# An expert's inner normalisation taken one expert ahead and turned outside TensorE

### Which function is being tuned?

```python
x = x + _layernorm(_L0_ffn_ref(_layernorm(x), ...))

def _L0_ffn_ref(x, ...):                       # x is already normalised once
    x_attn = _layernorm(x_flat, ln_g, ln_b) @ attn_w + attn_b + x_flat
    g = x_attn.reshape(2, E, tpe, Dx)          # two halves, eight experts, 256 rows, D = 256
    h = gelu(einsum('metd,edf->metf', g, w1) + b1)     # DFF = 1024
    y = einsum('metf,efd->metd', h, w2) + b2
    out = gelu(y @ next_w + next_b)
```

### Which lines change?

For experts 2 to 7, `inner` is issued at the end of the expert two before (behind `y_high`), the rows go to a DRAM tensor and come back in four loads, VectorE transposes the blocks into `xa` at f = 2, and ScalarE and VectorE read `xa` in place of the two PSUM banks. `turned(e + 1, 0)` moves from behind `gelu_out` at f = 3 to f = 2; `x4_turned(e + 1, 1)` moves to f = 4. TensorE no longer transposes for these experts. In `down_last`, the low-part products and the end of output half 0 come later in the same twelve matmuls. In the first batch of the attention layer, GpSimd's `shortcut(0)` waits until `o_lo` is written.

```diff
+        def by_blocks(e):
+            return not (isinstance(e, int) and e < 2)
+        def turned_tile(e, k):
+            return xa[:, k, :] if by_blocks(e) else turn_bank(e, k)[:, :]
+        inners_v = inners.rearrange("(t p) d -> p t d", p=P)
+        inners_q = inners.rearrange("(m r) (j c) -> j r m c", r=Q, j=NQD)
...
+            def store_l5(e):
+                wait_apart(sp, (x0_loaded, 16), (l5_ready, e + 1))
+                sp.dma_start(inners_v, l5[:, :, :]).then_inc(l5_stored, 16)
+            def load_l5(e):
+                wait_apart(sp, (x0_loaded, 16), (l5_stored, 16 * (e - 1)))
+                for j in range(NQD):
+                    sp.dma_start(l5[Q * j:Q * (j + 1), :, :].rearrange("r t (i c) -> r (t i) c", c=2 * Q),
+                                 inners_q[j]).then_inc(l5_loaded, 16)
...
             with sp.Fori(2, NX - 2) as e:
...
                 store_ratio(e + 2)
+                store_l5(e + 2)
+                load_l5(e + 2)
                 store(e - 1)
...
                     if is_first(b):
+                        pool.wait_ge(o_ready, KE)
                         shortcut(b)
...
             def inner(e):
...
+                    into, source = l5[:, t, :], xf[:, t, :]
+                    if by_blocks(e):
+                        into, source = grouped(into), plain(source)
...
                     if f == 2:
-                        if not last:
+                        if first:
                             inner(e + 1)
                         w2_high(e, 3)
...
                     if f == 3 and not first:
                         gelu_out(e - 1)
+                    if f == (3 if first else 2) and not last:
+                        turned(e + 1, 0)
                     if f == 3 and not last:
-                        turned(e + 1, 0)
                         turned(e + 1, 1)
...
                 if not last:
                     w1_high(e + 1, 1)
                     y_high(e, 1)
+                if ahead:
+                    inner(e + 2)
...
+            def turn_blocks(e, k):
+                dve.wait_ge(l5_loaded, 16 * NQD * (e - 1))
+                dve.wait_ge(xa_ready, 2 * e)
+                nc.vector.transpose(xa[:, k, :].rearrange("p (m r) -> p m r", r=Q), blocks(l5, k)
+                                    ).then_inc(l5_turned, 1)
...
+                    if f == 2 and not first and not last:
+                        turn_blocks(e + 1, 0)
+                        turn_blocks(e + 1, 1)
                     if f == 2 and not first:
                         w1_low(e, 3)
...
+                    if f == 3 and not first and not last:
+                        l5_low(e + 1, 0)
                     if f == 3 and not first:
                         gstats(e - 1)
-                    if f == 3 and not last:
-                        l5_low(e + 1, 0)
+                    if f == 3 and not first and not last:
                         l5_low(e + 1, 1)
                         x4_turned(e + 1, 0)
...
+                    if f == (3 if first else 4) and not last:
                         x4_turned(e + 1, 1)
...
                 if not last:
+                    y_low(e, 1)
                     w1_low(e + 1, 1)
-                    y_low(e, 1)
...
+            def down_last(e):
+                f, g = KF - 2, KF - 1
...
+                down_high(f, 0)
...
+                down_low(f, 0, False)
...
+                down_high(g, 0)
+                down_high(f, 1)
+                down_low(f, 1, False).then_inc(down_done, 1)
...
+                down_low(g, 0, True).then_inc(y_done, 1)
+                down_high(g, 1)
+                down_low(g, 1, True).then_inc(down_done, 1)
...
-                    if f == 3 and not last:
-                        if first:
-                            pe.wait_ge(a_ready, 4 * B)
+                    if f == 3 and first:
+                        pe.wait_ge(a_ready, 4 * B)
                         turn(e + 1, 0)
                         turn(e + 1, 1)
```

More of the change, by code:

```diff
@@ L80, in program @@
     ratios = nc.dram_tensor("ratios", [HALF], f32, kind="Internal").ap()
+    inners = nc.dram_tensor("inners_dram", [HALF, H], f32, kind="Internal").ap()
     hats = nc.dram_tensor("hats_dram", [T, H], f32, kind="Internal").ap()
@@ L358, in program @@
         l5_ready = sem("l5_ready")
+        l5_stored = sem("l5_stored")
+        l5_loaded = sem("l5_loaded")
+        l5_turned = sem("l5_turned")
         etr_done = sem("etr_done")
@@ L511, in _ @@
             store_half(1)
+            store_l5(2)
+            load_l5(2)
             load_ratio(2)
@@ L517, in _ @@
             store_ratio(3)
+            store_l5(3)
+            load_l5(3)
             store(0)
@@ L1030, in inner @@
                 act.wait_ge(e4_ready, e + 1)
-                act.wait_ge(etr_done, 2 * e)
+                if by_blocks(e) and not (isinstance(e, int) and e == 2):
+                    act.wait_ge(l5_turned, 2 * e - 4)
+                else:
+                    act.wait_ge(etr_done, 2 * e)
                 if is_first(e):
@@ L1034, in inner @@
                 for t in range(TH):
-                    last = nc.scalar.activation(l5[:, t, :], xf[:, t, :], ACT.Identity, bias=e6[:, t, :],
-                                                scale=e4[:, t, :])
+                    into, source = l5[:, t, :], xf[:, t, :]
+                    if by_blocks(e):
+                        into, source = grouped(into), plain(source)
+                    last = nc.scalar.activation(into, source, ACT.Identity, bias=e6[:, t, :], scale=e4[:, t, :])
                 last.then_inc(l5_ready, 1)
             def turned(e, k):
-                act.wait_ge(etr_done, 2 * e + k + 1)
+                if by_blocks(e):
+                    act.wait_ge(l5_turned, 2 * e + k - 3)
+                else:
+                    act.wait_ge(etr_done, 2 * e + k + 1)
                 act.wait_ge(attn_done, 2 * e)
@@ L1048, in turned @@
                 gain, shift = col[:, C_FG + k:C_FG + k + 1], col[:, C_FB + k:C_FB + k + 1]
-                nc.scalar.activation(l5_hi[:, k, :], turn_bank(e, k)[:, :], ACT.Identity, bias=shift, scale=gain)
-                nc.scalar.activation(l5T[:, k, :], turn_bank(e, k)[:, :], ACT.Identity, bias=shift, scale=gain
+                nc.scalar.activation(l5_hi[:, k, :], turned_tile(e, k), ACT.Identity, bias=shift, scale=gain)
+                nc.scalar.activation(l5T[:, k, :], turned_tile(e, k), ACT.Identity, bias=shift, scale=gain
                                      ).then_inc(l5_staged, 1)
@@ L1530, in x4_turned @@
                 nc.vector.tensor_tensor(xa[:, k, :].rearrange("d (t p) -> d t p", p=P),
-                                        turn_bank(e, k)[:, :].rearrange("d (t p) -> d t p", p=P),
+                                        turned_tile(e, k).rearrange("d (t p) -> d t p", p=P),
                                         ratio_row[:, :].rearrange("d (p t) -> d t p", t=TH), ALU.mult
@@ L1610, in expert @@
                                                        ).then_inc(nb_split, 1)
+                    if f == 3 and not first and not last:
+                        l5_low(e + 1, 0)
                     if f == 3 and not first:
                         gstats(e - 1)
-                    if f == 3 and not last:
-                        l5_low(e + 1, 0)
+                    if f == 3 and not first and not last:
                         l5_low(e + 1, 1)
                         x4_turned(e + 1, 0)
+                    if f == 3 and first:
+                        l5_low(e + 1, 0)
+                        x4_turned(e + 1, 0)
+                        l5_low(e + 1, 1)
+                    if f == (3 if first else 4) and not last:
                         x4_turned(e + 1, 1)
@@ L1953, in down, with down_high, down_low @@
                 last.then_inc(down_done, 1)
-            def down_last(e, d):
+            def down_high(f, d):
                 ds = slice(d * P, (d + 1) * P)
[L1958 to L1967, removed]
+                nc.tensor.matmul(Y[d][:, :], w2_lo[:, f, ds], h_hi[:, f % HR, :], start=False, stop=False)
+                nc.tensor.matmul(Y[d][:, :], w2_hi[:, f, ds], h_hi[:, f % HR, :], start=False, stop=False)
+            def down_low(f, d, stop):
+                return nc.tensor.matmul(Y[d][:, :], w2_hi[:, f, d * P:(d + 1) * P], h_lo[:, f % HR, :],
+                                        start=False, stop=stop)
+            def down_last(e):
+                f, g = KF - 2, KF - 1
+                pe.wait_ge(w2_ready, NQ * e + NQ)
+                pe.wait_ge(h_hi_ready, KF * e + f + 1)
+                down_high(f, 0)
+                pe.wait_ge(h_ready, KF * e + f + 1)
+                down_low(f, 0, False)
+                pe.wait_ge(h_hi_ready, KF * e + g + 1)
+                down_high(g, 0)
+                down_high(f, 1)
+                down_low(f, 1, False).then_inc(down_done, 1)
+                pe.wait_ge(h_ready, KF * e + g + 1)
```

(6 more changed lines are left out.)

### Where does the old version spend its time?

How to read it: one execution, slowest core, us unless ns; L and a number is a source line. 1 busy time by engine, 2 the same in 40 slices (tenths; PEclk the granted TensorE clock), 3 DMA queues, 4 the chain that set the end, 5 groups by cost and what they waited for, 6 DMA issues and landing times.

```text
span 616.5 us, 9627 instructions
## 1 busy us (share of the span) xinstructions
PE 603.9 (98%) x2960; PEld 505.6 (82%) x2960; DVE 492.0 (80%) x912; ACT 386.6 (63%) x669; POOL 298.7 (48%) x355
## 2 busy tenths in 40 slices
PE   8999999999999999999999999999999999999995
PEld 7777788878888878888878888888888888888884
DVE  6879987888977878887978778887786869696865
ACT  5883555683546582546584325768687887869663
POOL 5871904874205874215874020863727464464331
PEclk9999999999999999999999999999999999999998
DMA  7202322002322012422015105235361626346203
GB/s 271 61 1 69 104 68 70 0 26 78 104 68 69 2 35 68 120 51 68 0 36 169 53 0 171 91 100 189 100 204 52 204 63 193 109 148 202 90 0 103
DMA packets 58018, 55.61 MB, mean 90 GB/s; under 512 B 16128, under 2 KB 53760, under 8 KB 57984
## 3 DMA queue, kind: packets, MB, share of 16 engines
q1 hardware_dynamic: 57280, 54.26, 28.0%
q10 hardware_dynamic: 704, 0.93, 0.5%
HBM read 43.24 MB, written 11.94 MB: 90 GB/s over the span
## 4 chain that ended last, share of the span: by engine, by line
PE 86%; DVE 5%; POOL 4%; ACT 3%; issue 2%; DMA 1%; DVEq 0%; SPq 0%; ACTq 0%; POOLq 0%
PE A L61 15%; PE A L62 14%; PE A L63 14%; PE W L61 9%; PE W L63 9%; PE W L62 9%; PE A L1948 4%; PE A L1952 4%; PE A L1947 4%; PE W L1975 1%; PE W L1972 1%; PE W L1971 1%; PE W L1910 1%; DVE o_lo L1271 1%; DMA xin<-in_x 1%
## 5 line engine op out<-in xcount | busy, mean ns | idle before, releaser
L892 ACT ACTIVATE kn_hi<-W 128x512 fp32r<-128x512 f32 x64 | 38.0, 594 | 108.8 <-DVE W L1366 107.4
L61 PE MATMUL A<-kn_hi,v_lo 128*128 128x512 f32 x256 | 100.0, 391 | 0.0
L63 PE MATMUL A<-kn_hi,v_hi 128*128 128x512 f32 x256 | 99.8, 390 | 0.0
L62 PE MATMUL A<-kn_lo,v_hi 128*128 128x512 f32 x256 | 99.7, 390 | 0.0
L1549 DVE TENSOR_TENSOR h_lo<-h,h_hi 128x512 fp32r<-128x512 f32 x64 | 47.9, 758 | 37.4 <-ACT h L1065 37.4
L1064 ACT ACTIVATE h_hi<-A,b1c 128x512 fp32r<-128x512 f32 x64 | 44.3, 692 | 34.9 <-PE A L63 28.0
L745 POOL TENSOR_TENSOR w_lo<-w_raw,w_hi 128x512 fp32r<-128x512 f32 x32 | 46.3, 1452 | 36.3 <-ACT w_hi L1091 36.3
L61 PEld LDWEIGHTS A<-kn_hi,v_lo 128*128 128x128 f32 x256 | 48.1, 188 | 10.7 <-issue 0.6
L63 PEld LDWEIGHTS A<-kn_hi,v_hi 128*128 128x128 f32 x256 | 48.1, 188 | 10.2
L62 PEld LDWEIGHTS A<-kn_lo,v_hi 128*128 128x128 f32 x256 | 48.1, 188 | 10.1
L1361 DVE SCALAR_TENSOR_TENSOR kt<-W,bias 128x512 f32<-128x512 f32 x64 | 43.8, 684 | 13.1 <-PE W L63 12.8
(11 more groups left out here) (250 smaller groups left out, 1746.4 us busy)
## 6 DMA issues: line engine op xcount, KB each, us to landing
w_raw<-in_w SPq DMA_DIRECT2D x16, 1024.0 KB, 7.5
xres<-in_x SPq DMA_DIRECT2D x8, 512.0 KB, 3.5
x_dram<-xres SPq DMA_DIRECT2D x8, 512.0 KB, 3.0
xf<-x_dram SPq DMA_DIRECT2D x16, 256.0 KB, 2.8
xr<-x_dram SPq DMA_DIRECT2D x16, 256.0 KB, 8.7
out<-xr SPq DMA_DIRECT2D x14, 256.0 KB, 2.5
xin<-in_x SPq DMA_DIRECT2D x3, 1024.0 KB, 5.3
hats_dram<-xhat SPq DMA_DIRECT2D x6, 512.0 KB, 2.9
```

Source lines behind the costliest of these rows:

```text
L61: nc.tensor.matmul(out, w_lo, x_hi, start=start, stop=False)
L62: nc.tensor.matmul(out, w_hi, x_lo, start=False, stop=False)
L63: return nc.tensor.matmul(out, w_hi, x_hi, start=False, stop=stop)
```

### How long did it take before?

| what | value |
|---|---|
| time, median of 3 runs | 619.66 us (618.61 to 619.67) |
| the profiled execution | 618.3 us, span 616.5 us, granted clock 0.997 |
| busy, share of the span | PE 603.9 us (98%), DVE 492.0 us (80%), ACT 386.6 us (63%), POOL 298.7 us (48%) |
| `inner` of an expert, ACT, four instructions | 2.07 us |
| a block transpose of 128x512 on DVE | 0.69 us (median) |
| the quarter loads back from DRAM (`load_hats`), issue to landing | 3.1 us (median) |
| TensorE idle before the first batch's output product, until DVE's `o_lo` | 0.89 us |
| four `o_lo` there, while POOL runs `shortcut(0)` (7.41 us) | 4.68 us |

### What was expected?

The prediction took TensorE to set the time in the experts. It added 3.0 us for six experts to 619.66 us and took off 0.9 us for the first batch: about 621.8 us, range 617.0 to 624.6.

### What happened to the run time?

Run time went up by 1.3%.

The changed kernel takes 626.84 us (median of 4 runs, 625.82 to 628.08); the kernel before, in the same rounds, 619.48 us. The ratio is 1.0127, with a 95% interval of 1.0115 to 1.0139: slower by 7.4 us.

What follows compares the result with a forecast made beforehand.

Steps and rivals of the forecast that it cites:

- Which way and by what chain: In the experts: ScalarE must wait for the DRAM trip at step 2, then TensorE in steps 5 and 6; a net loss.
- The size of the wait: In the experts, TensorE waiting in steps 5 and 6: about 1.35 us an expert, a net loss of 0.5 us.
- SBUF is read faster: ScalarE reads SBUF much faster than PSUM: each expert gains 0.5 us, about 615.8 us; faster by over 0.2% had chance 0.24.
- the one taken as a model: DRAM trip: 3.0 us from store to first load, fourth load issued 1.4 us later, landing after 3.1 us, at 478.8.
- What the transposes give back: On TensorE in the experts: the eight transposes cost 0.87 us an expert, 5.2 us over the six that lose them.
- The order of w2's last products: In `down_last`: no wait to remove, `y_high` 1 moves from 468.21 to about 468.6, last expert may lose 0.1 us.
- GpSimd's wait in the first batch: In the attention layer's first batch: moving GpSimd's sums behind `o_lo` should give back TensorE's 0.89 us wait.
- The rival of a trip that lands a microsecond sooner: Trip about a microsecond shorter than the attention layer's: each expert gains 0.5 us, about 615.8 us; faster by over 0.2%: 0.24.

### Why was the prediction right in its mechanism and wrong in its size?

The main cause of the loss is a wait. The normalised rows are stored only when an expert has ended, since `inner` stands behind its `y_high`; they land about 10 us later, in step 2 of the expert that follows. VectorE and ScalarE, which take their work in order, stand there until then, so the outputs of step 3 come late and TensorE waits twice an expert. With the whole trip kept but nobody waiting for it, the kernel took 614.15 us instead of 626.84: the wait costs 12.7 us, 2.1 us an expert, and the transfers as such nothing that shows (without them it took 614.09 us). An earlier place for `inner` was not tried.

- **Which way and by what chain: right.** The prediction said that removing the transposes saves less than the wait for the trip costs, with TensorE waiting in steps 5 and 6. The trace of after shows those two waits in each of the six experts, 9.8 us of listed idle time in all, and lists none in front of their other steps.
- **The size of the wait, put at 1.35 us an expert, was the step that failed.** The prediction set it against 0.87 us saved and came to a loss of 3 us over six experts; 626.84 less 619.48 and the 1.5 us gained in the attention layer is a loss of 8.9 us. The wait is 2.1 us an expert. Three things make the difference. First, the chain was summed from durations, without the gaps between engines: from the start of `y_high` 1 to the end of `hidden` 4 it takes 17.54 us in the fifth of the six experts (529.92 to 547.46 us in the trace) and was estimated as 17.05 us. Of the 0.49 us between them, 0.33 us had passed when the transposes began. The work from `turned` 0 to `hidden` 4 takes 6.27 us, not 6.11, since the two `turned` take 0.71 us an instruction from SBUF where they took 0.66 us from PSUM; the prediction had held it possible that SBUF is read faster. Second, each wait has a tail: the second matmul after it starts 0.34 us behind the first, not 0.23 us, 0.2 us an expert, which the prediction did not count. Third, the first two trips of the six were longer than the one taken as a model: in the first, 3.87 us passed between the store and the first load instead of 3.0; in the second, the four loads took 2.77 us to issue instead of 1.9. Read from the starts of matmuls, TensorE lost 2.9 and 2.6 us in those two experts and 1.8 to 2.1 us in each of the other four. The sum of the prediction had also been rounded up on its way: its own terms give 485.55 us for `hidden` 4 and a wait of 1.19 us, which would have been farther off.
- **What the transposes give back, put at 0.87 us an expert: right where they stood, but not all of it was kept.** Where nobody waits for the trip, TensorE goes from the start of `up` 3 to that of `up` 5 in 5.44 us, and the kernel before took 6.35 us: 0.91 us. An expert there takes 27.7 us instead of 28.3, only 0.6 us less. The other 0.3 us went into small delays that the kernel before does not have, of about 0.1 us each, mostly behind the first matmul of `up` 6 and before and behind that of the next expert's `up` 0. Why they come was not tried. From the attention layer's gain alone (617.63 us) to 614.15 us it is 3.5 us for six experts, where 5.2 us had been predicted. In the changed kernel itself the account closes: from starts, the waits with their tails cost 2.2 us an expert, the transposes give back 0.9 us and other steps take 0.15 us more, which makes 8.7 us over the six experts.
- **The order of w2's last products: right that it has no wait to remove, and right that it moves the chain.** The prediction let it start the chain 0.4 us later, 2.4 us over six experts. With the old order put back, the changed kernel took 625.14 us, 1.7 us less: four of the six experts were 0.4 to 0.6 us shorter, but the first and the last had longer trips in that execution. For the last expert of all, where 0.1 us had been put down, the trace of after lists a wait of 0.18 us for `y_high` that the kernel before does not have.
- **GpSimd's wait in the first batch: right, and too low.** Put alone into the kernel before, it gave 617.63 us against 619.14, 1.5 us where 0.9 us had been predicted; the prediction counted only the wait in front of the output product, and a later one of 0.41 us for VectorE's `kn_lo` is gone too. The four `o_lo` took 4.68 us beside GpSimd's sums and 2.49 us alone. By the Trainium skill, page "SBUF — State Buffer", section "Who interferes with whom", a VectorE `tensor_tensor` with both inputs in SBUF contends with GpSimd's reads; the two traces agree.
- **The rival of a trip that lands a microsecond sooner did not come.** The changed kernel's loads land 3.1 us after their issue in the median, like the attention layer's. The Trainium skill, page "DMA: Bandwidth & Descriptors", section "Anatomy of one DMA — SWDGE (gpsimd) path", fits a transfer as 2.0 us plus its bytes over 436 GB/s, for DMAs issued from GpSimd. For 128 KB that is an estimate of 2.3 us; here, issued from SyncE in 256-byte pieces, the measured 3.1 us decides.

Moving the takers back (the transposes behind the previous expert's bias, `turned` 0 behind its GELU) with the trip untouched gave 619.70 us, 7.1 us less than the changed kernel, which shows that it is the place of the wait in the two engines' order that costs. That kernel was no faster than the kernel before (ratio 0.9999 to 1.0031): what the missing transposes give back went into shorter waits of TensorE for ScalarE and VectorE, most of them 0.3 us long, up to two an expert.

### What carries over to other kernels?

Before work is taken off the bounding engine through a longer path, write down when that path can start and who stands in line behind it: a DRAM trip of 7.8 us (from the store's issue until VectorE begins on the data) is free only if its taker is placed where nothing that the bounding engine needs comes behind it. Sum such a chain with the gaps between engines, taken from a trace of the same kind of hand-over, because the half microsecond that was missed here, in every pass of a loop, was as large as the net effect that was predicted. A part of a change that stands elsewhere (here one wait of GpSimd) is worth a run by itself: it was the only part of this one that made the kernel as it stands faster, and it hid 1.5 us of the loss.

### What was not expected of the hardware?

A wait of TensorE costs more than its bracket. Where 0.66 us of idle time is listed, the next product started 0.81 us later than in an unbroken stream, because the bracket counts from the shown end of the matmul before (0.39 us behind its start, where the next could have started after 0.23 us). The first matmul after a wait then shows 0.50 us instead of 0.39, and the second starts 0.11 us later than in an unbroken stream, with the granted clock at 0.999 over the span. The kernel without the trip shows the same tail, with no wait listed, behind the first matmul of `up` 6 (in one expert the first starts at 510.33 us and the second at 510.67). And ScalarE's affine pass over 128x512 was no faster from SBUF (0.71 us from start to start) than from PSUM (0.66 us).
